# A two-layer graph network: building the second layer's source-row one-hots two units ahead, and re-ordering the prologue's clearings

**Profile.** The page is one execution under the profiler, slowest core; times in us unless marked ns, Lnnn a source line. Parts: engine busy times, 40 slices in busy tenths (PEclk is TensorE's granted clock), DMA queues, the critical chain, the costliest instruction groups (busy, mean ns, idle before and its releaser), DMA issues.

```text
span 3398.3 us, 59247 instructions
## 1 busy us (share of the span) xinstructions
PE 2217.7 (65%) x12737; PEld 1872.8 (55%) x12738; DVE 1641.4 (48%) x5776; ACT 778.4 (23%) x2318; POOL 2395.0 (70%) x2514
## 2 busy tenths in 40 slices
PE   1477988889886766666556567767767844444444
PEld 0366777778776766666433335636535644344343
DVE  6767665445633334343355665564465533333333
ACT  4211212222121111111024443343333200000000
POOL 6677777777777777777577756557557577777776
PEclk9778657776576666665567877767777755555555
DMA  7233545555453433343222214414414422222222
GB/s 195 80 104 109 147 123 151 163 163 155 121 151 102 115 105 107 106 110 106 68 54 53 61 36 126 114 43 122 115 46 118 115 75 64 74 75 69 69 75 60
DMA packets 458587, 343.60 MB, mean 101 GB/s; under 512 B 134845, under 2 KB 415241, under 8 KB 458261
## 3 DMA queue, kind: packets, MB, share of 16 engines
q0 software_dynamic: 79616, 163.02, 17.6%
q1 hardware_dynamic: 313803, 143.57, 15.8%
q10 hardware_dynamic: 64842, 33.67, 3.4%
HBM read 314.38 MB, written 25.67 MB: 100 GB/s over the span
## 4 chain that ended last, share of the span: by engine, by line
PE 29%; POOL 27%; issue 19%; DVE 11%; DVEq 6%; ACT 4%; DMA 2%; ACTq 1%; POOLq 0%; SPq 0%
POOL ring L599 27%; PE bank L1464 11%; PE bank L1552 9%; PE bank L1571 8%; ACT agg L813 3%; DVEq L1350 2%; DVE SS L1010 1%; DVE work L1292 1%; DVE agg L1292 1%; DVE agg L1018 1%; DMA ring<-h_table,idx 1%; DVE work L1290 1%; DMA agg<-in_x 1%; DVE win_a L1301 1%; DVEq L1290 0%
## 5 line engine op out<-in xcount | busy, mean ns | idle before, releaser
L599 POOL DMA_INDIRECT ring<-g_table,idx x1244 | 1177.8, 947 | 566.6 <-issue 365.6
L599 POOL DMA_INDIRECT ring<-h_table,idx x1204 | 1142.5, 949 | 394.9 <-issue 354.3
L1464 PE MATMUL bank<-SS,ring 128*128 128x80 f32 x4976 | 1014.5, 359 | 575.7 <-DMA ring<-g_table,idx 365.6
L1464 PEld LDWEIGHTS bank<-SS,ring 128*128 128x128 f32 x4976 | 976.5, 274 | 708.4 <-issue 542.7
L1018 DVE TENSOR_TENSOR agg<-agg,bank 128x80 f32 (+1 forms) x933 | 192.1, 234 | 1082.8 <-PE bank L1464 1056.2
L1552 PE MATMUL bank<-work,agg 128*128 128x490 bf16 x984 | 367.5, 509 | 298.3 <-ACT agg L813 294.1
L1301 DVE TENSOR_TENSOR win_a<-win_a,bank 128x490 f32 x544 | 359.7, 661 | 227.2 <-PE bank L1552 223.7
L813 ACT ACTIVATE agg<-agg 128x128 bf16<-128x128 bf16 x984 | 315.1, 390 | 495.8 <-DVE agg L1292 491.7
L1010 DVE TENSOR_SCALAR SS<-bank,dst_tab,w_tab 128x80 f32<-128x80 f32 x1248 | 363.6, 354 | 15.5 <-DVE work L1121 11.0
L713 ACT ACTIVATE es<-ef 128x256 f32<-128x256 f32 x390 | 160.4, 411 | 778.5 <-DVE agg L1018 716.5
L1464 PE MATMUL bank<-SS,es 128*66 128x80 f32 x2488 | 329.9, 292 | 4.3 <-ACT es L715 4.1
(11 more groups left out here) (203 smaller groups left out, 1383.4 us busy)
## 6 DMA issues: line engine op xcount, KB each, us to landing
ef<-in_edge_attr SPq DMA_DIRECT2D x390, 128.0 KB
work<-h_table SPq DMA_DIRECT2D x114, 320.0 KB
work<-g_table SPq DMA_DIRECT2D x114, 320.0 KB
ring<-g_table,idx POOLq DMA_INDIRECT x1244, 2.5
ring<-h_table,idx POOLq DMA_INDIRECT x1204
x_table<-work ACTq DMA_DIRECT2D x14, 448.0 KB, 3.4
g_table<-work ACTq DMA_DIRECT2D x14, 448.0 KB
work<-x_table ACTq DMA_DIRECT2D x14, 448.0 KB
```

The lines of the kernel that those rows point to most:

```text
L599: pool.indirect_dma_start(ring[0:rows, u, k * D:(k + 1) * D], None, table[:, :], bass.IndirectOffsetOnAxis(ap=idx[0:rows, par, u, k:k + 1] ...
L1464: last = mm(to, left, tiles[0:rows, k, :], start=(k == 0), stop=(k == K - 1))
```

**Starting point.**

| what | value |
|---|---|
| median of 3 runs | 3388.74 us |
| profiled execution, its own time | 3400.11 us |
| its span in the trace | 3398.3 us |
| busy: PE, PEld, DVE, ACT, POOL | 65%, 55%, 48%, 23%, 70% |
| mean granted TensorE clock | 0.671 of full speed |
| chain that ended last, largest shares | POOL ring 27%, PE bank L1464 11%, L1552 9%, L1571 8% |
| clearing of `agg[:, 1, :]` on POOL (L625) | starts at 78.48, 10.65 us |
| clearing of `win_a` on POOL (L627) | starts at 92.97, 9.73 us |
| first `S` of the first layer's edge loop (L1024) | starts at 109.63 |

**Task.**

```python
# x: 12500 x 128, 200000 edges sorted by dst, edge_attr: 200000 x 64
h = relu(layernorm(x))
m = edge_attr @ W_edge + h[src]
agg = segment_sum(m, dst); deg = segment_sum(1, dst)
x = x + relu((agg * max(deg, 1)**-0.5)[:, None] @ W0 + b0)
h = relu(layernorm(x))
# second layer: weighted graph convolution, self loops of weight 1
norm = dinv[row] * w * dinv[col]          # dinv from the sum of w by destination
x = x + relu(segment_sum((h @ W1)[row] * norm[:, None], col) + b1)
```

**Change tried.** In the second layer `hoh` gets a function and a semaphore of its own, is built two units ahead, and ScalarE's `weighted` waits for it and no longer for `vb`. In the prologue the part of `agg[:, 1, :]` that holds no edge rows is cleared by POOL before its gathers, the rest in pieces of 512 columns; POOL's other clearings of `agg` go by 7 blocks, one moves from DVE to POOL, and `win_a` is cleared by ScalarE behind the first ring normalization. `windows` runs on DVE behind the first batch of x (before: behind the fourth), `first_dst` within the third batch, and ScalarE's table copies stand one batch earlier.

```diff
# second layer
 def weighted(unit, par, tiles):
-    act.wait_ge(L1.v_ready, unit + 1)
+    act.wait_ge(L1.o_ready, unit + 1)
     act.wait_ge(L1.hot_done, unit + 1)
...
 def source_hots(L, unit, par, tiles):
     dve.wait_ge(L.hot_done, unit + 1)
-    if L is L1:
-        dve.wait_ge(L.l_ready, unit + 1)
     for h in range(tiles):
...
-        last = nc.vector.tensor_scalar((lw0, hoh)[L is L1][:, par, h, :], iota_h[:, 0:P],
-                                       hlo[:, bass.ds(col, 1)], None, ALU.is_equal)
+        if L is L0:
+            last = nc.vector.tensor_scalar(lw0[:, par, h, :], iota_h[:, 0:P], hlo[:, col], None, ALU.is_equal)
     last.then_inc(L.v_ready, 1)
+
+def row_hots(unit, par, tiles):
+    dve.wait_ge(L1.l_ready, unit + 1)
+    for h in range(tiles):
+        last = nc.vector.tensor_scalar(hoh[:, par, h, :], iota_h[:, 0:P],
+                                       hlo[:, bass.ds(unit + (UA, 0)[h], 1)], None, ALU.is_equal)
+    last.then_inc(L1.o_ready, 1)
...
# hot_body on VectorE
+    if L is L1:
+        row_hots(b.unit, 0, b.tiles)
+        row_hots(b.unit + 1, 1, b.tiles)
     source_hots(L, b.unit, 0, b.tiles)
...
             if at < most - 1:
                 source_hots(L, b.unit + (at + 1), (at + 1) % 2, b.tiles)
+            if L is L1 and at < most - 2:
+                row_hots(b.unit + (at + 2), at % 2, b.tiles)
             add_hot(L, b.unit + at, at % 2, offs[n])
# prologue, GpSimd
+pool.memset(agg[:, 1, 2 * RL:NP], 0.0).then_inc(agg_zero, 1)      # before the first gathers
...
-    pool.memset(agg[:, 0, CUTS[g] * P:CUTS[g + 1] * P], 0.0).then_inc(agg_zero, 1)
+    zero_blocks(CUTS[g], CUTS[g + 1])                              # 7 blocks at a time
...
 pool.wait_ge(tab_t, 2 * K)
-pool.memset(agg[:, 1, :], 0.0).then_inc(agg_zero, 1)
+for n in range(2 * RL // CH):
+    pool.memset(agg[:, 1, n * CH:(n + 1) * CH], 0.0).then_inc(agg_zero, 1)
+zero_batch(NBT - 2)
 zero_batch(NBT - 1)
-pool.memset(win_flat[:, :], 0.0).then_inc(L0.win_zero, 1)
# prologue, ScalarE, behind the ring normalization
+for b in range(0, NB, 2 * FB):
+    hi = min(b + 2 * FB, NB)
+    act.activation(win_a[:, b:hi, :], ident[:, 0:DW].unsqueeze(1).to_broadcast([P, hi - b, DW]),
+                   ACT.Copy, scale=0.0).then_inc(L0.win_zero, 1)
# prologue, VectorE, in the loop over batches of x
+    if g == 2:
+        first_dst()
...
+    if g == 0:
+        windows()
     if g == NBT - 2:
         affine0(g)
-        windows()
...
-first_dst()
...
-dve.wait_ge(h_out[NBT - 2], 16)
-nc.vector.memset(agg[:, 0, CUTS[NBT - 2] * P:CUTS[NBT - 1] * P], 0.0).then_inc(agg_zero, 1)
```

More of the change, by code:

```diff
@@ L82, in gnn_two_layers @@
     SPARE = 22
+    ZEROS = sum(-(-(hi - lo) // G) for lo, hi in zip(CUTS, CUTS[1:])) + 2 * 5 + 2
     HOT_ITEMS = U + (JA + NS) * (U + HE) + NS * U
@@ L266, in __init__ @@
                 self.l_ready = sem(f"l_ready{n}")
+                self.o_ready = sem(f"o_ready{n}")
                 self.hot_done = sem(f"hot_done{n}")
@@ L607, in _, with zero_blocks @@
                 gathers(L0, x, 0, 0, u, P, 2)
+            def zero_blocks(lo, hi):
+                for b in range(lo, hi, G):
+                    pool.memset(agg[:, 0, b * P:min(b + G, hi) * P], 0.0).then_inc(agg_zero, 1)
             def zero_batch(g):
                 pool.wait_ge(h_out[g], 16)
-                pool.memset(agg[:, 0, CUTS[g] * P:CUTS[g + 1] * P], 0.0).then_inc(agg_zero, 1)
+                zero_blocks(CUTS[g], CUTS[g + 1])
             for g in range(NBT - 2):
@@ L688, in _ @@
             sqrt0(0)
-            for g in range(1, NBT - 1):
+            for g in range(1, NBT - 2):
                 sqrt0(g)
                 norm_rows(g - 1, range(CUTS[g - 1], CUTS[g]))
-            blocks = range(CUTS[NBT - 2], CUTS[NBT - 1])
+            sqrt0(NBT - 2)
+            blocks = range(CUTS[NBT - 3], CUTS[NBT - 2])
             head = len(blocks) - 2 * K * LB
-            norm_rows(NBT - 2, blocks[0:head])
-            sqrt0(NBT - 1)
+            norm_rows(NBT - 3, blocks[0:head])
             for n in range(2 * K):
                 table(n)
-                norm_rows(NBT - 2, blocks[head + n * LB:head + (n + 1) * LB])
+                norm_rows(NBT - 3, blocks[head + n * LB:head + (n + 1) * LB])
+            sqrt0(NBT - 1)
+            blocks = range(CUTS[NBT - 2], CUTS[NBT - 1])
+            norm_rows(NBT - 2, blocks[0:2 * G])
             act.wait_ge(vx_ok, 1)
             act.activation(half(qx, 0), half(vx, 0), ACT.Sqrt).then_inc(sqrt_x_ok, 1)
-            norm_rows(NBT - 1, range(CUTS[NBT - 1], NB - PB))
+            norm_rows(NBT - 2, blocks[2 * G:])
             act.wait_ge(we_t, 1)
             act.activation(weT, gt[0][:, 0:DE], ACT.Copy).then_inc(we_tc, 1)
+            norm_rows(NBT - 1, range(CUTS[NBT - 1], NB - PB))
             act.wait_ge(wew_t, 1)
@@ L1285, in source_hots @@
                 dve.wait_ge(L.hot_done, unit + 1)
-                if L is L1:
-                    dve.wait_ge(L.l_ready, unit + 1)
                 for h in range(tiles):
-                    col = unit + (UA, 0)[h]
-                    last = nc.vector.tensor_scalar(vb[par][h], iota_h[:, 0:NW], hkeys[:, bass.ds(col, 1)], None,
-                                                   ALU.is_equal)
-                    last = nc.vector.tensor_scalar((lw0, hoh)[L is L1][:, par, h, :], iota_h[:, 0:P],
-                                                   hlo[:, bass.ds(col, 1)], None, ALU.is_equal)
-                last.then_inc(L.v_ready, 1)
+                    col = bass.ds(unit + (UA, 0)[h], 1)
+                    last = nc.vector.tensor_scalar(vb[par][h], iota_h[:, 0:NW], hkeys[:, col], None, ALU.is_equal)
+                    if L is L0:
+                        last = nc.vector.tensor_scalar(lw0[:, par, h, :], iota_h[:, 0:P], hlo[:, col], None, ALU.is_equal)
+                last.then_inc(L.v_ready, 1)
+            def row_hots(unit, par, tiles):
[4 more added lines that the diff above has]
+                last.then_inc(L1.o_ready, 1)
             def add_hot(L, unit, par, off):
@@ L1337, in hot_body @@
                     dve.wait_ge(L.applied, b.f * FS + GS)
-                    dve.wait_ge(L.win_zero, b.f * U + 1)
+                    dve.wait_ge(L.win_zero, b.f * U + U)
                 if L is L0:
                     dve.load(starts, hmeta[0:1, bass.ds(b.edge + M_EDGE, HE)])
+                if L is L1:
+                    row_hots(b.unit, 0, b.tiles)
+                    row_hots(b.unit + 1, 1, b.tiles)
                 source_hots(L, b.unit, 0, b.tiles)
@@ L1388, in edge_loop @@
                 hot_tables(L)
-                dve.wait_ge(L.win_zero, 1)
+                dve.wait_ge(L.win_zero, U)
                 dve.sem_inc(L.hot_added, 2)
@@ L1414, in _ @@
             dve.wait_ge(iota_ps, 1)
-            dve.wait_ge(agg_zero, NBT + 2)
+            dve.wait_ge(agg_zero, ZEROS)
             dve.sem_inc(seeded, 2)
@@ L1418, in _ @@
             dve.wait_ge(seeded, 2 * (NG + 1))
-            dve.sem_inc(L1.win_zero, 1)
+            dve.sem_inc(L1.win_zero, U)
             edge_loop(L1, node_group1)
```

**After the run.** New time over old: 0.9533, so faster.

The median is 3235.0 us (3231.1 to 3237.5, 4 runs) against 3392.1 us (3385.6 to 3397.3, 4 runs): a ratio of 0.9533, 95% interval 0.9516 to 0.955.

What follows compares the result with a forecast made beforehand. The prediction took hand-overs between engines, none of them full, to bound bodies B, with TensorE at the lower clock left after the change. It summed 3388.7 - 70 - 8 - 18 = 3293, leaned to 3298 us, range 3250 to 3345.

Steps and rivals of the forecast that it cites:

- the hand-overs set bodies B, and POOL waits there for ring slots: Second layer's bodies B: no engine full, ScalarE and TensorE wait in turn; POOL, needing some 5 us a chunk, awaits slots.
- 1.3 us a chunk in 54 chunks, 70 us: Bodies B: hoh two units ahead takes a chunk from a mean of 9.1 us to 7.8, saving 70 us.
- about 7 for this case: Bodies B at TensorE's higher clock: VectorE sets about 7 us a chunk.
- POOL as a floor: Bodies B: POOL needs some 5 us for a chunk's four gathers, so it doesn't set the pace.
- bodies A give 8 us: Second layer's bodies A: already near POOL's pace, they give some 8 us.
- the prologue gives 18 us: Prologue: splitting and moving clearings shortens VectorE instructions of 10.67 and 8.71 us; with the shorter chain, 18 us.
- a stall of the second batch: Prologue: the ranges stall the second batch of x, part of the slower case, about 3410 us, chance 0.02.
- VectorE's new waits for the weighting stall every unit: Second layer: VectorE's waits ahead of additions stall 216 units by 0.5 us each; slower case, about 3410 us, chance 0.02.

**Why the prediction missed: right in place and direction, too small in size.**

A unit's product takes two one-hots that VectorE makes: `hoh`, which ScalarE weights first, and `vb`. In the second layer four bodies A come first (14 units in 10 chunks each), then six bodies B with nine chunks of four units each; a body F behind each body B applies its sums, and the two make a pair.

The main cause of the 157 us is the second layer's row one-hot (`hoh`) built two units ahead. With that alone the kernel took 3245.9 us, about 145 less than before; with the prologue's part alone 3382.1, 9 less. Built one unit ahead with the same separate semaphore, everything else as in the change, it took 3396.4 us against 3391.1 before: no gain at all. What counts is that ScalarE's weighting of a unit no longer stands behind VectorE's addition and two one-hots; each unit went from a product through VectorE and ScalarE to the next product, and now ScalarE works beside the product in between. Over the six pairs TensorE's waits for the weights fell from 203.9 to 44.3 us; 100.4 us of waits for `vb` came in their place.

- *Forecast: the hand-overs set bodies B, and POOL waits there for ring slots.* Right. POOL's waits for VectorE's additions in the second layer fell from 165.2 to 7.9 us, and its span of gathers from 1715.4 us (1668.1 to 3383.5) to 1555.7 (1664.7 to 3220.4).
- *Forecast: 1.3 us a chunk in 54 chunks, 70 us, since TensorE at the lower clock leaves 7.8 of 9.1 us.* This term failed: the six pairs of bodies B and F gained 139.9 us. Both ends were off. The mean chunk before was 9.4 us, not 9.1, and the one after 6.9, not 7.8; 2.5 x 54 = 135. The step that failed most is the end after, priced with TensorE at 1.2 GHz throughout. The granted clock of five pairs was 0.72 before and 0.89 after: with most of the waits between products gone, many chunks ran at 1.00 (2.4 GHz) and the others mostly at 0.77. Where the clock stayed lowest, at 0.57 to 0.63 in the first chunk of five bodies B, a chunk took 7.3 to 8.0 us, about the forecast's 7.8. At 1.00 it takes 6.2 to 6.7 us with VectorE busy for 5.1 to 5.9, so VectorE and the wait behind its one-hots of the destinations (`S`) are near the limit; the forecast had named about 7 for this case. The clock alone doesn't make the gain: a chunk granted about 0.75 took 9.0 to 9.2 us before and 7.1 to 7.6 after, one at 1.00 took 8.6 before.
- *POOL as a floor.* Four gathers a chunk take 5.0 us, 100 a pair, close to the 101.5 that a pair takes now. It isn't what holds the pair: with three gathers of four a pair took 100.6 to 103.6 us.
- *Forecast: bodies A give 8 us.* Mis-sized: the stretch up to the first body B gave 27.7. Part of this is only moved: POOL gathered there at the same pace before as after (190 gathers in 238 us, 160 in 202), so the slow bodies had been filling the ring for later. Behind the last F 552 gathers were left in place of 545, and the kernel after is 8.3 us slower there.
- *Forecast: the prologue gives 18 us, its long clearings having held VectorE for 10.67 and 8.71 us.* The term failed, though it is small: the prologue's part alone gave 9 us. The clearings were sized rightly: alone they gave 18 us (3372.9 us against 3391.2). The rest of the prologue's change took some 9 back (two intervals that just touch), and the forecast, which had seen ScalarE's normalization become the limit there, took next to nothing off for it. By the trace the ranges (`windows`) now stand on VectorE's in-order queue ahead of the second batch's statistics and wait 15.67 us for the edge rows; ScalarE's normalization ends at 90.0 us, against 77.0 with the clearings alone. The ranges, the first destinations and the table copies were not run apart, so which of them costs it is argued and not shown. The forecast named a stall of the second batch only as a way to lose outright; the whole was faster all the same.
- *Forecast's danger: VectorE's new waits for the weighting stall every unit.* Didn't come: VectorE stood idle for 37.4 us in front of `hoh` over the kernel, where 0.5 us in each of 216 units would be 108, and its idle time before the addition fell from 227.2 to 71.5 us.

A better size stood on the page before: POOL works through 1244 gathers in the second layer, and of its 566.6 us idle in front of them 365.6 were issue, its own pace from gather to gather. The other 201 us, 165.2 of them waits for ring slots, are what the second layer could lose at most by keeping the ring in motion; 160 of them went. A sum from the chunk's chain needs the rate at which the engines run once they don't wait, and that rate was read while they waited.

**What to carry to other kernels.**

When a unit passes through three engines in turn, build the first one's part far enough ahead that the middle engine's work starts on the release of its own buffer; a separate semaphore without the distance bought nothing here (ratio 1.0014). Size such a change by two bounds: the waits, not the issue gaps, of the engine that does a fixed amount of work through the stage, and the busiest engine's time per unit with TensorE at both levels of its clock, since its clock may rise as its waits shrink (0.72 to 0.89 here). On an in-order queue, work that waits for a late transfer doesn't belong ahead of work whose data has come, however early its result would be nice to have.

**What the runs showed of the hardware that was not expected.**

Cutting a GpSimd clearing into pieces did not reliably let VectorE in. With the clearings alone VectorE's 128x20 copy stood from 73.49 to 78.81 us, through all ten pieces of 0.51 us that GpSimd ran from 74.06 to 78.77; in the kernel after, a 128x20 operation stood 2.82 us while four pieces of 0.83 us ran back to back. Yet with the clearings alone a like copy at 84.01 us stood only 0.68 us, until the first of three pieces of 0.84 us ended; what decides how long a copy waits is not shown. The Trainium skill, in "SBUF — State Buffer", section "SBUF: two separate sides", says that the port pair that VectorE and GpSimd share is an exclusive lock: between a GpSimd operation and a VectorE operation in a 2-port performance mode, the one that starts first holds the pair for the whole instruction. The single clearing of 10.65 us beside an operation of 10.67 agrees; a wait through ten pieces is longer than one instruction. Nor was every VectorE operation held: `TENSOR_SCALAR` and `COPY` operations were, while three `TENSOR_TENSOR` operations that VectorE began beside the 9.73 us clearing of the kernel before, at 93.58 to 93.79 us, took their usual 0.19 us each, and the batch statistics ran beside the clearings at their usual 0.2 us each (89.59 to 93.55 us). By the trace less clearing ran beside VectorE after the change: part of it was moved ahead of the gathers, and that of `win_a` to ScalarE. Splitting and moving were not run apart.

The granted clock of the second layer's bodies B and F rose from 0.72 to 0.89 although TensorE did the same instructions (2326 in both stretches of five pairs) in 447 us of busy time before and 374 after; the waits between them shrank. That the shorter waits raised the clock is argued from this; no run changed the one without the other.
